# Taking the gate's band product for two batches at once, and lowering x2 ahead of the result

## The diff under test

Four band products of two columns take the place of eight of one column. The pair for batches b and b+1 (b even) is issued in layer 1 of b+2, after chunk 2, which is after layer 3 of b; the last pair (6, 7) is issued in layer 3 of batch 7. On ScalarE both sigmoids of a pair stand together at the end of the even iteration, before b3 is raised. On VectorE both 1 + gate stand together in the odd iteration. In iterations 1 to 6 VectorE lowers x2T before it makes the result of the batch before; in the last iteration h3 too is lowered before that result.

```diff
--- before.py
+++ after.py
@@ -352,7 +352,7 @@
                 nc.scalar.copy(x2T_hi[:, b % 2, :], ps_x2T[:, :]).then_inc(x2T_hi_ready, 1)
 
             def gate_rows(b):
-                act.wait_ge(conv_done, b + 1)
+                act.wait_ge(conv_done, b // 2 + 1)
                 if b == 0:
                     act.wait_ge(inv_length_ready, 1)
                 nc.scalar.activation(gate[:, b:b + 1], ps_conv[:, b:b + 1], ACT.Sigmoid, scale=inv_length[:, b:b + 1]).then_inc(gate_ready, 1)
@@ -391,12 +391,14 @@
                 raise_x2T(b)
                 if b + 2 < B:
                     raise_w1(b + 2, 0)
-                gate_rows(b)
                 if b + 1 < B:
                     copy_x2(b + 1)
                 raise_h3(b)
                 if b + 2 < B:
                     raise_w1(b + 2, 1)
+                if b % 2 == 0 and b + 2 < B or b == B - 1:
+                    gate_rows(b // 2 * 2)
+                    gate_rows(b // 2 * 2 + 1)
                 if b + 1 < B:
                     raise_b3(b + 1)
             act.wait_ge(x4_ready, B)
@@ -521,17 +523,19 @@
             for oc in range(C):
                 lower_x1T(1, oc)
             for b in range(B):
-                if 0 < b < B - 1:
-                    result(b - 1, slice(0, D))
                 lower_x2T(b)
                 if b == B - 1:
+                    lower_h3(b)
+                if b % 2 == 1:
+                    open_gate(b - 1)
+                    open_gate(b)
+                if b > 0:
                     result(b - 1, slice(0, D))
                 if b + 2 < B:
                     lower_w1(b + 2, 0)
-                open_gate(b)
                 if b + 1 < B:
                     sum_x2(b + 1)
-                lower_h3(b)
+                    lower_h3(b)
                 if b + 2 < B:
                     lower_w1(b + 2, 1)
             for cols in HALVES:
@@ -602,6 +606,8 @@
                     nc.tensor.matmul(ps, hi[:, c, rows], w1_lo[b % 4][:, c, :], start=False, stop=False)
                     if c == after_first:
                         transpose_x2(b - 1)
+                    if c == 2 and b >= 2 and b % 2 == 0:
+                        convolve(b - 2)
                 for c in range(C):
                     last = nc.tensor.matmul(ps, lo[:, c, rows], w1_hi[b % 4][:, c, :], start=False, stop=(c == C - 1))
                 last.then_inc(l1_done, 1)
@@ -617,13 +623,14 @@
                 last.then_inc(x2T_done, 1)
 
             def convolve(b):
-                pe.wait_ge(row_sum_ready, b + 1)
+
+                pe.wait_ge(row_sum_ready, b + 2)
                 if b == 0:
                     pe.wait_ge(band_step, TAPS)
                     pe.wait_ge(x1T_lo_ready, C + 2)
                 else:
                     pe.wait_ge(gate_ready, b)
-                nc.tensor.matmul(ps_conv[:, b:b + 1], band[:, :], row_sum[:, b:b + 1], start=True, stop=True).then_inc(conv_done, 1)
+                nc.tensor.matmul(ps_conv[:, b:b + 2], band[:, :], row_sum[:, b:b + 2], start=True, stop=True).then_inc(conv_done, 1)
 
             def layer3(b, between):
                 ps, hi, lo = ps_l3[b % 2][:, :], x2T_hi[:, b % 2, :], x2T_lo[:, b % 2, :]
@@ -637,10 +644,10 @@
                         pe.wait_ge(w3_lo_ready, c + 1)
                     nc.tensor.matmul(ps, hi[:, tokens(c)], w3_hi[:, c, :], start=(c == 0), stop=False)
                     nc.tensor.matmul(ps, hi[:, tokens(c)], w3_lo[:, c, :], start=False, stop=False)
-                    if c == 0:
-                        convolve(b)
                     if c == 1:
                         low_rank3(b, hi, lo)
+                    if c == 2 and b == B - 1:
+                        convolve(b - 1)
                 between()
                 for c in range(C):
                     nc.tensor.matmul(ps, lo[:, tokens(c)], w3_hi[:, c, :], start=False, stop=False)
```

## The computation

```python
x = x + (x @ W0.T + bias0 + low_rank0[b](x))     # layer 0
x = x + x @ W1[id1[b]].T                         # layer 1: a 512x512 matrix for each batch; its result is "x2"
# layer 2: a gate for each token
mask = arange(512) < length[b]
y    = sum(x * mask, over features) / length[b]
yc   = conv1d(y, conv_w)                         # five taps along the 128 tokens
x    = x + x * sigmoid(yc)
x = x + (x @ W3.T + bias3 + scale * low_rank3[b](x))   # layer 3
```

## The kernel as it stood

| | |
|---|---|
| median of 3 runs | 99.47 us (99.45 to 99.51) |
| the profiled execution | 99.31 us, span 97.7 us |
| PE busy | 91.9 us (94%) |
| PE weight loads busy | 75.8 us (78%) |
| DVE busy | 69.6 us (71%) |
| ACT busy | 54.3 us (56%) |
| POOL busy | 49.7 us (51%) |
| granted TensorE clock | 1.0 over the span |
| ACT gate, L358, x8 | 0.262 us each |
| ACT raise of b3, L318, at 75.16 | 0.62 us |
| DVE result of a batch, L474, at 76.56 | 0.75 us |
| DVE lowering of x2T, L408, at 70.74 | 0.69 us |
| DVE lowering of half a w1, L408, at 71.69 | 1.28 us |
| DVE masked row sum, L459, at 73.77 | 0.90 us |
| DVE 1 + gate, L464, at 73.29 | 0.15 us |
| idle time of PE from 48 us on | no wait listed |
| store of a batch, 256 KB, issue to landing | 2.0 us (median) |

### Its profile

How to read it: one execution, slowest core, us unless ns; L and a number is a source line. 1 busy time by engine, 2 the same in 40 slices (tenths; PEclk the granted TensorE clock), 3 DMA queues, 4 the chain that set the end, 5 groups by cost and what they waited for, 6 DMA issues and landing times.

```text
span 97.7 us, 1676 instructions
## 1 busy us (share of the span) xinstructions
PE 91.9 (94%) x514; PEld 75.8 (78%) x514; DVE 69.6 (71%) x116; ACT 54.3 (56%) x100; POOL 49.7 (51%) x66
## 2 busy tenths in 40 slices
PE   3999999999999996999999999999999999999960
PEld 3757888889898894978888888888888888888830
DVE  2041699997499999999978877876877877714530
ACT  2354589982699444695565466448448447235200
POOL 5920600000556799049999595694793920915000
PEclk9999999999999999999999999999999999999999
DMA  1899999888999998854028839649551060110203
GB/s 45 258 264 302 377 400 279 274 221 329 318 348 280 359 346 273 310 216 111 17 107 213 335 113 285 269 138 292 232 168 60 0 212 23 53 55 0 86 22 107
DMA packets 8942, 19.78 MB, mean 202 GB/s; under 512 B 998, under 2 KB 2278, under 8 KB 8934
## 3 DMA queue, kind: packets, MB, share of 16 engines
q1 hardware_dynamic: 8688, 19.54, 59.9%
q0 software_dynamic: 96, 0.01, 0.7%
q10 hardware_dynamic: 150, 0.13, 0.4%
HBM read 17.58 MB, written 2.10 MB: 201 GB/s over the span
## 4 chain that ended last, share of the span: by engine, by line
PE 56%; DMA 14%; DVE 13%; SPq 6%; issue 3%; ACT 2%; POOL 1%; DVEq 1%
PE bank L638 9%; PE bank L646 8%; PE bank L639 8%; DMA w_raw<-w0T_dram 7%; DMA w_raw<-w1T_dram 7%; PE bank L601 7%; PE bank L602 7%; PE bank L606 7%; DVE w_lo L408 5%; PE bank L661 4%; PE bank L616 4%; DVE x1T_lo L445 3%; DVE b_cat L408 2%; PE bank L585 2%; PE bank L649 2%
## 5 line engine op out<-in xcount | busy, mean ns | idle before, releaser
L408 DVE TENSOR_TENSOR x_lo<-x_raw,x_hi 128x512 fp32r<-128x512 f32 (+1 forms) x16 | 15.9, 1007 | 8.8 <-ACT x_hi L287 7.6
L243 POOL TENSOR_TENSOR b_cat<-ab_raw,b_cat 32x512 fp32r<-32x512 f32 x8 | 12.9, 1607 | 17.0 <-ACT b_cat L318 17.0
L408 DVE TENSOR_TENSOR w_lo<-w_raw,w_hi 128x512 fp32r<-128x512 f32 (+1 forms) x16 | 16.8, 1062 | 3.3 <-ACT w_hi L305 3.2
L638 PE MATMUL bank<-w_hi,x2T_hi 128*128 128x512 f32 x32 | 13.6, 426 | 0.0
L249 POOL TENSOR_TENSOR w_raw<-w_raw,identity_halo 128x256 f32<-128x256 f32 x8 | 5.9, 755 | 13.5 <-DMA w_raw<-w1T_dram 13.5
L639 PE MATMUL bank<-w_lo,x2T_hi 128*128 128x512 f32 x32 | 12.6, 393 | 0.0
L352 ACT CAST x2T_hi<-bank 128x512 fp32r<-128x512 f32 x8 | 4.7, 589 | 8.5 <-PE bank L616 8.5
L305 ACT CAST w_hi<-w_raw 128x1024 fp32r<-128x1024 f32 x8 | 8.4, 1051 | 1.2 <-POOL w_raw L249 1.2
L646 PE MATMUL bank<-w_hi,x2T_lo 128*128 128x512 f32 x32 | 8.8, 396 | 0.0
L305 ACT CAST x_hi<-x_raw 128x1024 fp32r<-128x1024 f32 x8 | 8.4, 1054 | 0.0
L358 ACT ACTIVATE gate<-bank,inv_length 128x1 f32<-128x1 f32 x8 | 2.1, 262 | 11.0 <-PE bank L626 11.0
(11 more groups left out here) (84 smaller groups left out, 228.5 us busy)
## 6 DMA issues: line engine op xcount, KB each, us to landing
w_raw<-w1T_dram SPq DMA_DIRECT2D x8, 512.0 KB, 6.3
x_raw<-w1T_dram SPq DMA_DIRECT2D x8, 512.0 KB, 5.5
ab_raw<-ab_dram SPq DMA_DIRECT2D x8, 288.5 KB, 4.3
out_dram<-w_raw SPq DMA_DIRECT2D x7, 256.0 KB, 2.0
w_raw<-ab_dram SPq DMA_DIRECT2D x6, 288.0 KB, 4.8
x_raw<-xT_dram SPq DMA_DIRECT2D x5, 256.0 KB, 7.8
w_raw<-w0T_dram SPq DMA_DIRECT2D x4, 256.0 KB, 6.0
w_raw<-w3T_dram SPq DMA_DIRECT2D x4, 256.0 KB, 6.5
```

The source lines that it names most:

```text
L243: nc.gpsimd.tensor_tensor(b_lo, ab3_raw[0:G, b % 2, B_COLS], b_lo.bitcast(F32), ALU.subtract).then_inc(b3_lo_ready, 1)
L408: return nc.vector.tensor_tensor(out_, full, hi.bitcast(F32), ALU.subtract)
L638: nc.tensor.matmul(ps, hi[:, tokens(c)], w3_hi[:, c, :], start=(c == 0), stop=False)
```

## On the chip

The kernel now needs 2.6% more time.

The changed kernel takes 102.17 us (median) against 99.47 us: 1.026 times the time of before, 95% interval 1.0216 to 1.0304. It is slower, by nearly the amount forecast. The profiled execution took 102.31 us, its span is 100.6 us (97.7 before), and the granted clock is 0.999, so the clock is no part of it. Medians are of all executions and ratios leave out those in a slower state, which matters in one place only: the kernel with b3 ahead of the gates has a median of 100.09 us over ten executions and of 99.62 us over the five that its ratio goes by, against 99.33 us for the kernel before.

The account below looks back on a forecast made before the run. The prediction took TensorE to bound the kernel. From 99.5 us it took off 0.9 for band products, added 3.6 for stalls (three times 1.2) and 0.2 for the store: 102.4, given as 102.3 us, range 100.3 to 103.6.

Parts of the forecast that it names:

- What bounds the kernel: Whole kernel: TensorE is the limit, busy 94% of the span, with no wait of it listed after 48 us.
- The gain of four band products: TensorE: one band product delays the matmul behind it by 0.22 us; four fewer give back 0.9 us.
- x2T held up on ScalarE: ScalarE, pairs 0, 2, 4: x2T raised only after band product, both gates and b3, at about 72.0 instead of 70.12.
- The first stall: Start of layer 3, three stages: its weight load waits for the raised x2T, so TensorE stalls 0.4 us each.
- The second stall: Last matmul of layer 3, three stages: VectorE starts late, h3 is ready near 76.7 against 75.0, stalling 0.8 us each.
- VectorE's order as a cause: VectorE between x2T and h3: two gates (0.15 us each) and the result (0.75) counted within the late chain.
- the late store: End of the kernel: batch 6's result comes later, so its store meets the last two, costing 0.2 us by estimate.

## Afterwards

### Why the prediction was right

**What bounds the kernel: right.** The prediction took TensorE as the limit after 48 us, with no wait listed, so that each new wait counts in full. From the first matmul of layer 1 of batch 2 to the last matmul of all, TensorE takes 2.97 us longer, and the span grows by 2.9.

**The gain of four band products, 0.9 us: right.** The prediction put one band product at 0.22 us and counted four fewer. A product of two columns delays the matmuls behind it by 0.22 us, as one of a single column did. With the paired products and VectorE's new order kept, and only ScalarE's two gates put right behind the raising of x2T, the kernel took 98.35 us, 1.0% less than before (ratio 0.9898, 0.9866 to 0.993): 1.0 us, against 0.88 us for four products.

**The main cause, x2T held up on ScalarE: right.** The prediction said that the raising of x2T, now behind the wait for the band product, two gates and b3, would start 1.9 us late in three stages. In the trace ScalarE is idle for 2.87 us behind the end of its earlier work and starts x2T 1.89 us after the transposition (63.95 to 65.84), where the kernel before started it at once; within its stage x2T starts 1.86 us later than before. This is the measured cause of the slowdown: moving both gates behind x2T takes the kernel from 102.17 us (ratio to before 1.026) to 98.35 us (0.9898) and removes every wait of TensorE in this stretch. The Trainium skill says of the same thing, in "PSUM — Partial Sum Buffer", section "Engine vs sequencer instructions", that the queues of ScalarE, VectorE and GpSimdE are strict FIFO. The trace agrees: x2T's input lies ready for 1.89 us behind a gate's wait.

**The first stall, 0.4 us: right.** The prediction had the first weight load of layer 3 wait 0.4 us for the raised x2T, in three stages; it waited 0.43, 0.43 and 0.42 us.

**The second stall, 0.8 us: right in mechanism, a little too large, and near it partly by luck.** The prediction had layer 3's last matmul wait another 0.8 us for the lowered h3, because VectorE starts its chain late. That chain (lower x2T, two gates, result, half of w1, masked sum, h3) was put at 4.1 us from x2T ready to h3 lowered; it took 4.18, 4.16 and 3.88 us in the three stages. The prediction priced the lowering of w1 at 1.28 us; in the first two stages it took 1.67 and 1.66 us, and the closer overlap of the rest made that up. In the third it took 1.22 us, and there the chain was 0.2 us shorter than forecast. The last matmul waited 0.72, 0.71 and 0.42 us. Per stage the two together were put at 1.2 us; the stages grew by 1.19, 1.19 and 0.93, 3.3 us against 3.6 forecast.

**VectorE's order as a cause: no cause by itself, but a size.** The prediction counted the result and the two gates (1.05 us) in the late chain. Put alone into the kernel before, x2T's lowering ahead of the result gave 99.29 us, no change (ratio 0.9998, 0.9965 to 1.0032). In the changed kernel, taking the gates and the result back ahead of x2T's lowering saved 1.8 us (100.36 us, ratio 1.0101 against 1.026): by the traces 1.0 us in the three stages with a late x2T and 0.4 us in a wait for w1. The order costs only once x2T is late.

**The step that missed: the late store, "0.2 us by estimate".** The prediction let the store of batch 6 meet the last two. The result of batch 6 does come later (issued with the last stores), but from the last matmul to the end of the span it is 3.8 us in both kernels (93.90 to 97.7, 96.78 to 100.6). This term measured 0.

**What the sum did not hold: a wait for w1.** In one stage the weight load waited 0.55 us for the lowered half of w1, which had taken 2.01 us instead of 1.22. That stage grew by 0.15 us although it had lost a 0.22 us product: about 0.37 us that the prediction did not name. With both gates put behind x2T that lowering took 1.23 us and the stage 7.17 us instead of 7.57. It stands against 0.3 us too much in the stalls and 0.2 us for the store: these misses nearly cancel, and that the forecast (a sum of 102.4 us, given as 102.3) lies within 0.2 us of 102.17 is luck. The mechanism is not.

**The two stalls are one lateness.** The prediction added the wait at layer 3's first matmul and the one at its last, and its sum holds, since it counted the second from the delayed start of layer 3. But they do not come off one by one. With only the raising of b3 (the next batch's low-rank operand of layer 3) put ahead of the gates, x2T was ready 0.5 us sooner in its stage and the first stall vanished; h3 came 0.76 us sooner in the stage looked at, and the three stages grew by 0.18, 0.43 and 0.20 us over before instead of 1.19, 1.19 and 0.93. The kernel took 99.62 us, which is not told apart from the kernel before (ratio 0.9984, 0.9932 to 1.0036). The stage's end follows h3 alone; the wait at the layer's first matmul only shortens the one at its last.

### What to carry to other kernels

An operation that waits for a far-off producer should stand, on an engine that works in order, behind the instructions whose inputs are ready sooner: batching two small steps saved 0.9 us on the bounding engine and cost 3.8 us because the pair was queued ahead of x2T, and moving the pair's two gates on ScalarE turned 102.17 us into 98.35. When an operand comes late, follow the next engine's whole list from it to the last thing that the stage needs: the stage's length is set there, and not by the first wait that the profile names. An order that is free while its input is on time (99.29 us against 99.36) can cost a microsecond or two once the input is late.

### What the runs showed of the hardware that was not expected

VectorE's lowering of half a w1 (128x1024, both inputs in SBUF) has no fixed duration here. Of the ten from 50 us on in the kernel before, eight took 1.23 to 1.29 us and two 1.35 and 1.70; in the changed one there are 1.66 and 2.01 us, and 2.25 us with b3 put ahead of the gates. Timeline of the changed kernel at the 2.01 us, and at one of 1.22 us before it:

```profile
82.81 1.22 DVE L410 TENSOR_TENSOR w_lo<-w_raw,w_hi 128x1024 fp32r<-128x1024 f32 x1
83.00 1.35 POOL L238 TENSOR_TENSOR a_cat<-a_scaled,a_cat 128x128 fp32r<-128x128 f32 x1
...
84.91 1.27 POOL L243 TENSOR_TENSOR b_cat<-ab_raw,b_cat 32x512 fp32r<-32x512 f32 x1 [0.56 <-ACT b_cat L318]
84.93 0.28 DVE L410 TENSOR_TENSOR h_cat<-bank,h_cat 32x128 fp32r<-32x128 f32 x1
85.25 2.01 DVE L410 TENSOR_TENSOR w_lo<-w_raw,w_hi 128x1024 fp32r<-128x1024 f32 x1
...
87.31 0.19 PEld L605 LDWEIGHTS bank<-w_hi,x1T_hi 128*128 128x128 f32 x1 [0.55 <-DVE w_lo L410]
```

GpSimd's instruction was running when VectorE's began, and ended 0.93 us later (84.91 + 1.27 = 86.18); VectorE's took 0.79 us more than 1.22. Two more are alike: 0.44 us more where GpSimd had 0.57 left (the 1.66 us), and 1.03 us more where it had 1.16 left (the 2.25 us). An overlap alone does not do it: at 82.81 VectorE began first and took its 1.22 us, and GpSimd's instruction, which began 0.19 us later, took 1.35 us where the same one took 0.45 to 0.47 for six of the other seven batches. So in these rows the instruction that began second is the one that is longer. This was read from the traces and not tested by a run of its own.

The Trainium skill bears on both numbers. "VectorE: DVE Perf Modes", section "The TRN2 errata", gives (N+151)/0.96 ns for a float32 tensor_tensor add, by estimate 1.22 us for N = 1024: the undisturbed rows agree. "SBUF — State Buffer", section "Who interferes with whom", says that a VectorE instruction with two SBUF inputs contends with a GpSimd one that reads SBUF, and that whoever issues first holds the shared pair. By that rule VectorE would be held for the 0.93 us that GpSimd had left; the trace shows 0.79 more, 0.14 less than that (0.13 less in the two like it), and spans on GpSimd are rough. The rows at 82.81 and 83.00 agree with the rule in the other direction.
